# A two-layer local-attention kernel: first tiles cut to their needed queries, narrower V products, the norm offset as an operation of its own, and new orders

## The chip, the cores and the metric

The kernel runs on the 8 cores of one Trainium2 chip. No core talks to another. The metric is the device time in microseconds (us) of the slowest core. Before the change it is 149.0 us, the median of 3 runs (148.83 to 149.07).

## The reference, cut to what matters

```python
xn = _layernorm(x)                        # x: 4 sequences of 1024 tokens, 128 features
s  = _L0_attn_ref(xn, Wqkv, Wout)         # 16 heads of 8, blocks of 32 tokens, causal in the block, rotary
g  = _silu(_L0_ffn_ref(xn, ...))          # two layers, below
x  = x + s * g

def _layer(x, wqkv, qs, ksc, wo, lg, lb, w1, b1, w2, b2):
    qkv = shift_token(x) @ wqkv           # 8 heads of 64
    q, k = l2norm(q) * qs, l2norm(k) * ksc
    q, k = rotary_xpos(q, k)
    o = local_attention(q, k, v)          # windows of 64, each query sees its window and the one before
    x = x + o @ wo
    h = shift_token(x)
    h = (h - mu) / jnp.sqrt(var + 1e-05) * lg + lb
    a, g = jnp.split(h @ w1 + b1, 2, axis=-1)        # HID = 341
    return x + (a * gelu(g)) @ w2 + b2
```

A layer needs for a token its own window and the one before it, so of a core's own half sequence two layers reach 132 tokens back. Those tokens are computed too, as a lead-in that is not returned.

## The kernel before, in words

A core works on 640 tokens, five tiles of 128. The features lie across the 128 partitions, the tokens along the free dimension. The work of one core is written as steps, and four tables of names (PE_STEPS, ACT_STEPS, DVE_STEPS, POOL_STEPS) give for each engine the order in which it issues them. Each engine runs its list strictly in that order; semaphores say when a step may start. Tables named B_... give the PSUM bank of each step, and `take` makes TensorE wait until the readers of the bank's last content are done. So a step can wait for data, for a bank, or for whatever stands ahead of it on its engine.

The parts are these. A numbered step such as `scores:5` belongs to tile 5 of the stream, where tiles 0 to 4 are layer 0 and tiles 5 to 9 layer 1.

- Start: `n_centre`, `n_variance`, `n_scale` are the input norm in three chunks; `warm` steps are matmuls of a constant that keep TensorE at work until the first projection can start.
- Block attention, steps `a_...`, five tiles: `a_project`, `a_values` (the V product, L525), `a_scores` (L503), `a_turn`, `a_output`, `a_out_turn`, `a_out_project`. `a_spread` (VectorE, L976) reads the V product and masks it by head.
- Layer attention, ten tiles: `q_project`, `k_project`, `v_project` (L568 to L588) are three fp32r matmuls of 512 columns each, on a high and a low part of the input (`input_high`, `input_low`) and of the weights (`wqkv_high`, `wqkv_low`). `q_square`, `q_sum`, `norm_floor`, `norm_log`, `norm_inverse` make the norms, `q_multiply` (L1013) the rotary products, `q_add` and `q_scale` (GpSimd) the rest, the same for k. `q_turn` and `k_turn` transpose four blocks of 128x128; `scores` (L606) adds the mask and 16 products; `maxima` and `subtract` (L1044, L1052) are the softmax's first half, in two groups of heads; `p_turn`, `exps`, `values` (L634), `normalise` (L1062), `o_turn`, `o_copy`, `output` (L657) finish. V of the window before comes through VB, which SyncE copies from V by DMA (L438, L441).
- Feed-forward, six chunks: `f_centre`, `f_square`, `f_variance`, `f_logarithm`, `f_inverse` make the norm, `f_scale` (L1092) writes `fx`, and `f_ups` multiplies it by `w1`. The norm's scale was put into `w1` by `w1_scale` (ScalarE, L766), its offset into the bias by `f_bias` (TensorE, L666, 6 one-column matmuls a layer, 12 records) and `f_bias_add` (VectorE, L947). `f_gate` is the gelu, `f_hidden` the product, `f_down` and `f_add` the end. The gelu and the exponential need different ScalarE tables; the program loads one at each switch, 10 times.
- End: `gate_product`, `gate_tanh`, `gate` and the store.

All fp32 matmuls show in the profile as two records, so 16 products are 32 records.

Of the kernel before, what the change touches and what calls it, by code (L numbers as in the profile page):

```python
# [106 lines left out]
B_FSTAT = (7, 7, 5, 2, 6, 1)
B_FUP = (3, 5, 6, 0, 5, 4, 0, 6, 3, 2, 6, 7, 0, 1, 6, 0, 1, 2)
B_FY = (6, 7, 3, 0, 6, 0)
B_FBIAS = (1, 4)  # L110
# [6 lines left out]
    a_project:7 v_project:0 q_project:1 k_project:1 a_project:8 a_project:9 f_bias:0 q_project:2 q_project:3
    v_project:1 k_project:2 q_turn:0 f_bias:1 a_project:10 k_turn:0 k_project:3 a_project:11 q_project:4 k_turn:1
    k_project:4 q_turn:1 scores:0 v_project:2 v_project:3 q_turn:2 scores:1 q_turn:3 k_turn:2 p_turn:0 p_turn:1
    a_values:1 k_turn:3 values:0 scores:2 scores:3 o_turn:0 p_turn:2 p_turn:3 output:0 values:1 p_turn:4  # L120
    v_project:4 a_scores:0 k_turn:4 p_turn:5 p_turn:6 o_turn:1 values:2 output:1 p_turn:7 q_turn:4 a_turn:0
    f_centre:0 values:3 f_variance:0 o_turn:2 scores:4 o_turn:3 output:2 f_ups:0 f_ups:1 f_ups:2 a_scores:1
    output:3 f_down:0 p_turn:8 a_output:0 f_centre:1 a_scores:2 f_variance:1 p_turn:9 k_project:5 q_project:5
    q_project:6 values:4 a_out_turn:0 v_project:5 k_project:6 f_ups:3 f_ups:4 o_turn:4 a_turn:1 f_ups:5 a_values:2
    k_turn:5 q_turn:5 output:4 scores:5 f_centre:2 f_down:1 f_variance:2 a_turn:2 a_values:3 a_output:1 k_turn:6
    k_project:7 q_turn:6 q_project:7 f_ups:6 f_ups:7 f_ups:8 v_project:6 scores:6 p_turn:10 p_turn:11 f_down:2
    k_project:8 q_project:8 v_project:7 values:5 a_out_turn:1 p_turn:12 p_turn:13 v_project:8 k_turn:7 q_project:9
    values:6 q_turn:7 k_project:9 o_turn:5 scores:7 a_output:2 k_turn:8 output:5 o_turn:6 q_turn:8 v_project:9
    output:6 k_turn:9 scores:8 f_centre:3 q_turn:9 p_turn:14 p_turn:15 f_variance:3 scores:9 p_turn:16 p_turn:17
    values:7 f_ups:9 f_ups:10 f_ups:11 o_turn:7 values:8 output:7 p_turn:18 p_turn:19 o_turn:8 a_values:4 values:9  # L130
    a_scores:3 output:8 o_turn:9 a_out_project:0 a_out_project:1 a_scores:4 f_centre:4 a_out_turn:2 output:9
# [10 lines left out]
    wqkv_high:4 wqkv_high:5 q_copy:2 q_copy:3 exps:0 exps:1 k_copy:2 k_copy:3 w1_scale:0 norm_floor:4 w1_scale:1
    v_copy:3 norm_log:4 norm_inverse:4 o_copy:0 exps:2 exps:3 exps:4 v_copy:4 exps:5 k_copy:4 o_copy:1 exps:6
    exps:7 f_square:0 q_copy:4 f_logarithm:0 f_inverse:0 a_exps:0 o_copy:2 f_gate:0 o_copy:3 f_gate:1 f_gate:2
    exps:8 f_square:1 f_logarithm:1 f_inverse:1 exps:9 k_square:5 q_square:5 q_square:6 norm_floor:5 norm_log:5
    k_square:6 v_copy:5 norm_inverse:5 f_gate:3 norm_floor:6 o_copy:4 a_out_turned:0 f_gate:4 f_gate:5 k_copy:5
# [1152 lines left out]
```

## Time and profile before

| | |
|---|---|
| median of 3 runs | 149.0 us (148.83 to 149.07) |
| the profiled execution | 148.94 us, its span on the slowest core (core 5) 147.1 us |
| spans of all cores | 144.1 to 147.1 us |
| busy on core 5 | PE 137.2 us (93%), DVE 118.6 (81%), ACT 92.5 (63%), POOL 61.7 (42%) |
| chain that ended last, by engine | PE 62%, DVE 19%, issue 9%, ACT 5%, DMA 2% |
| instructions | 4668, of them 1735 matmul records |

PE is TensorE, DVE VectorE, ACT ScalarE, POOL GpSimd, SP SyncE. A busy share says how long an engine had an instruction under way; matmuls overlap, so the length of a step on PE is read from the start of its first matmul to the start of the next step's. The chain is followed back from the last instruction, at each step to what released it. "Issue" is time in which the engine waited for nothing that the profile shows.

### The profile page before, as it was taken

What the parts mean: (1) busy time and instruction counts of PE and PEld (TensorE: products, weight loads), DVE (VectorE), ACT (ScalarE), POOL (GpSimd) and SP (SyncE); (2) the same over time, 40 slices, a digit from 0 to 9 for tenths busy, and PEclk for the clock granted to TensorE, in tenths of its full rate; (3) what the DMA queues carried; (4) which work ended last, traced back from release to release, by engine and by line L of the source; (5) the groups of instructions that cost most, each with busy time, mean ns of one, the idle gap of its engine ahead of it and who ended that gap; (6) DMA issues with size and microseconds to landing.
All of it is one profiled execution on the core that took longest, in us unless ns stands there. A gap on an engine that the chain in (4) does not pass through costs nothing.

```text
span 147.1 us, 4668 instructions; the slowest of 8 cores (144.1 to 147.1 us)
## 1 busy us (share of the span) xinstructions
PE 137.2 (93%) x1735; PEld 114.7 (78%) x1735; DVE 118.6 (81%) x258; ACT 92.5 (63%) x202; POOL 61.7 (42%) x67
## 2 busy tenths in 40 slices
PE   4899799899999999999999999999999999999980
PEld 4796678487788889888787898867888898887860
DVE  3075977999999995779998799999997856765774
ACT  3255829478877465773668849968564579048750
POOL 2054795978995650000057641964882000000000
PEclk9999959999999999999999999999999999999999
DMA  2899994030102131000003000204201000000001
GB/s 40 239 295 319 292 325 104 0 72 2 38 4 56 25 72 36 4 0 4 2 0 77 0 7 0 66 14 94 52 2 41 0 4 0 4 0 4 2 22 53
DMA packets 5733, 8.74 MB, mean 59 GB/s; under 512 B 656, under 2 KB 2832, under 8 KB 5712
## 3 DMA queue, kind: packets, MB, share of 16 engines
q1 hardware_dynamic: 5712, 8.45, 21.2%
q8 instruction: 14, 0.23, 0.7%
q14 instruction: 7, 0.06, 0.1%
HBM read 5.64 MB, written 0.28 MB: 40 GB/s over the span
## 4 chain that ended last, share of the span: by engine, by line
PE 62%; DVE 19%; issue 9%; ACT 5%; DMA 2%; DVEq 1%; SPq 0%; ACTq 0%
PE ps L463 48%; PE ps L472 14%; DMA x_in<-in_xT 2%; DVE R L1113 2%; DVE nt L1026 2%; DVE qsin L1019 2%; ACT L726 2%; DVE ksin L1040 2%; DVE prob L1057 1%; DVE qcos L1021 1%; DVE kcos L1042 1%; DVE hid L1104 1%; ACT gel L884 1%; ACT sq L799 1%; DVE vexp L981 1%
## 5 line engine op out<-in xcount | busy, mean ns | idle before, releaser
L463 PE MATMUL ps<-wqkv,lsplit 128*128 128x512 f32 x90 | 26.5, 421 | 0.8 <-DVE lsplit L1009 0.5
L1206 POOL TENSOR_TENSOR kr<-kcos,ksin 128x512 f32<-128x512 f32 x10 | 12.8, 1282 | 31.3 <-DVE kcos L1042 31.3
L463 PEld LDWEIGHTS ps<-wqkv,lsplit 128*128 128x128 f32 x90 | 15.8, 192 | 4.9 <-issue 1.6
L853 ACT ACTIVATE pT<-ps 128x512 f32<-128x512 f32 x20 | 11.3, 595 | 9.8 <-PE ps L472 7.0
L1194 POOL TENSOR_TENSOR qr<-qcos,qsin 128x512 f32<-128x512 f32 x10 | 12.8, 1278 | 7.0 <-DVE qcos L1021 7.0
L1048 DVE TENSOR_REDUCE smax<-ps 128x4 f32<-128x512 f32 x20 | 13.0, 680 | 2.2 <-PE ps L463 2.2
L726 ACT ACT_TABLE_LOAD x10 | 12.8, 1283 | 0.9 <-PEq L1291 0.7
L463 PE MATMUL ps<-fx,w 128*128 128x256 f32 (+7 forms) x72 | 13.0, 327 | 0.2 <-DVE R L1113 0.2
L1057 DVE TENSOR_TENSOR prob<-ps,smax 128x512 f32<-128x512 f32 x20 | 13.0, 680 | 0.1
L463 PEld LDWEIGHTS ps<-VB,pT 128*64 128x64 f32 x160 | 10.1, 137 | 2.6 <-issue 2.5
L463 PEld LDWEIGHTS ps<-fx,w 128*128 128x128 f32 (+1 forms) x72 | 10.6, 178 | 1.7 <-issue 0.5
L463 PE MATMUL ps<-VB,pT 128*64 128x65 f32 x160 | 11.4, 224 | 0.2 <-DVE pA L971 0.2
L463 PE MATMUL ps<-V,pT 128*64 128x65 f32 x160 | 11.5, 224 | 0.0
L463 PE MATMUL ps<-oT,wo 128*128 128x128 f32 x80 | 11.1, 282 | 0.2 <-ACT oT L858 0.2
L472 PE MATMUL ps<-const,prob 128*128 128x128 f32 x80 | 10.9, 275 | 0.2 <-DVE prob L1057 0.2
L1211 POOL TENSOR_TENSOR kr<-kr,rnorm 128x512 f32<-128x512 f32 x10 | 10.4, 1044 | 1.3 <-ACT rnorm L822 1.1
L463 PEld LDWEIGHTS ps<-oT,wo 128*128 128x128 f32 x80 | 9.7, 191 | 1.4 <-issue 1.1
L1199 POOL TENSOR_TENSOR qr<-qr,rnorm 128x512 f32<-128x512 f32 x10 | 10.5, 1054 | 0.5 <-ACT rnorm L822 0.4
L463 PE MATMUL ps<-kT,qT 64*64 64x128 f32 x320 | 10.5, 269 | 0.0
L463 PE MATMUL ps<-mean_w 128*128 128x128 f32 x36 | 8.2, 410 | 2.0 <-DVE mean_w L915 2.0
L463 PEld LDWEIGHTS ps<-V,pT 128*64 128x64 f32 x160 | 10.1, 137 | 0.0
L463 PEld LDWEIGHTS ps<-kT,qT 64*64 64x64 f32 x320 | 9.4, 133 | 0.7
(118 smaller groups left out, 325.1 us busy)
## 6 DMA issues: line engine op xcount, KB each, us to landing
VB<-V SPq DMA_DIRECT2D x19, 130.0 KB, 2.3
wqkv_in<-in_wqkv SPq DMA_DIRECT2D x6, 256.0 KB, 6.1
w_in<-in_w SPq DMA_DIRECT2D x1, 682.0 KB, 10.8
ltab<-in_ltab SPq DMA_DIRECT2D x2, 320.0 KB, 6.3
arot<-in_arot SPq DMA_DIRECT2D x1, 640.0 KB, 9.7
wo<-in_wo SPq DMA_DIRECT2D x1, 512.0 KB, 11.9
awt<-in_awt SPq DMA_DIRECT2D x1, 384.0 KB, 7.4
w<-in_w SPq DMA_DIRECT2D x1, 384.0 KB, 12.7
```

What stands on the lines that cost most here:

```text
L463: return nc.tensor.matmul(out_, l, r, start=start, stop=stop, skip_group_check=True)
L472: return nc.tensor.matmul(out_, in_, unit, is_transpose=True, start=True, stop=True, skip_group_check=True)
L726: act.add_instruction(mybir.InstLoadActFuncSet(name=nc.get_next_instruction_name(), engine=mybir.EngineType.Activation, act_func_set_id=wh ...
L853: nc.scalar.activation(pT[:, grp, :], ps[:, B_PT[n], :], ACT.Exp).then_inc(l_exp[grp], 1)
L1019: v.tensor_tensor(qsin[:].rearrange("p (h s d) -> p h s d", h=HEADS, s=2), turned_halves(ps[:, B_Q[i], :]), row_halves(L, 1, m), ALU.mult)
L1026: v.tensor_reduce(nt[:, i % 2, 0:HEADS], hd(sq[:, 0, :]), AX_X, ALU.add).then_inc(l_qsum, 1)
L1048: v.tensor_reduce(smax[:, i % 2, PAIRS * grp:PAIRS * (grp + 1)], ps[:, B_S[2 * i + grp], :].rearrange("p (s k) -> p s k", s=PAIRS), AX_X, ...
L1057: v.tensor_tensor(prob[:, i % 2, grp, :].rearrange("p (s k) -> p s k", s=PAIRS), ps[:, B_S[2 * i + grp], :].rearrange("p (s k) -> p s k", ...
L1194: g.tensor_tensor(qr[:, i % 2, :], qcos[:], qsin[:], ALU.add).then_inc(l_qadd, 1)
L1199: g.tensor_tensor(hd(qr[:, i % 2, :]), hd(qr[:, i % 2, :]), rnorm[:, i % 2, 0:HEADS].unsqueeze(2).broadcast_to([P, HEADS, HD]), ALU.mult). ...
L1206: g.tensor_tensor(kr[:, i % 2, :], kcos[:], ksin[:], ALU.add).then_inc(l_kadd, 1)
L1211: g.tensor_tensor(hd(kr[:, i % 2, :]), hd(kr[:, i % 2, :]), rnorm[:, i % 2, HEADS:2 * HEADS].unsqueeze(2).broadcast_to([P, HEADS, HD]), AL ...
```

## The change

Six things change, all in one kernel file.

1. NARROW = {0: 64, 5: 32}. In the first tile of each layer only the last 64 (layer 0) or 32 (layer 1) rows are later used as queries. These two tiles compute only those queries, and lay the heads in 2 or 4 groups across the partitions, so every query operation of the tile runs on 256 or 128 columns and not on 512. The keys and values of the tiles stay whole.
2. The query projection of these two tiles is one fp32 matmul for each group, straight from the input R and the unsplit weights wqkv_in.
3. `values` of these tiles reads V alone; the three VB copies for them are gone, and the zeroing of VB and kT.
4. `a_values` makes for each 32 partitions only the 32 columns that they need (the heads are reordered in the weights); `a_spread` broadcasts them. `a_scores` uses a 32x32 mask product for each quadrant and goes through the quadrants in another order.
5. `w1_scale`, `f_bias` and `f_bias_add` are gone. A new ScalarE step `f_move` computes fh = fx * scale + offset for each of the six chunks, between `f_scale` and `f_ups`.
6. The four order tables, the bank tables and the number of `warm` steps (18 before, 19 now) are new.

```diff
+NARROW = {0: P // 2, TILES: P // 4}
...
+        def q_groups(i):
+            return P // q_rows(i)
...
             def q_project(i):
                 take(B_Q[i], (l_qsq, i + 1), (l_qmul, i + 1))
-                project(i, 0, B_Q[i], l_q)
+                if i in NARROW:
...
+                    for r, rows in enumerate(group_rows(i)):
+                        last = mm(ps[rows, B_Q[i], 0:w], R[2 * L][:, P - q_rows(i):P], wqkv_in[:, w * r:w * r + w])
...
             def scores(i):
...
+                if i in NARROW:
...
+                    for c in range(nc_):
+                        for r, rows in enumerate(group_rows(i)):
+                            for grp in range(2):
+                                last = mm(ps[rows, B_S[2 * i + grp], c * P:(c + 1) * P],
+                                          qT[half[grp], i % 2, c, n * r:n * r + n],
+                                          kT[half[grp], r * nc_ + c, m * P + WIN:m * P + WIN + P], False, True)
...
             def values(i):
...
+                if i in NARROW:
...
+                                last = mm(ps[rows, B_O[i], at * OW:(at + 1) * OW],
+                                          pT[:, par, c * P + rows.start:c * P + rows.stop],
+                                          V[:, i % 3, h * OW:(h + 1) * OW])
...
             def a_values(t):
...
-                        last = mm(ps[32 * r:32 * r + 32, B_AV[t], P * n:P * n + P],
-                                  tile(X, t)[:, 32 * b:32 * b + 32], awv)
+                        last = mm(ps[32 * r:32 * r + 32, B_AV[t], w * n:w * n + w],
+                                  tile(X, t)[:, 32 * b:32 * b + 32], awv[:, w * r:w * r + w])
...
+            def f_move(f):
+                L, w = f // NCH, FCHUNKS[f // NCH][f % NCH][1]
+                act.wait_ge(vecs_in, 16)
+                act.wait_ge(f_scaled, f + 1)
+                wait(act, f_up, NPART * (f - 1))
+                nc.scalar.activation(fh[:, f % 2, 0:w], fx[:, f % 2, 0:w], ACT.Identity, bias=vecs[:, L, 1:2],
+                                     scale=vecs[:, L, 0:1]).then_inc(f_moved, 1)
...
             def f_ups(n):
-                pe.wait_ge(w1_made, L + 1)
-                pe.wait_ge(f_scaled, f + 1)
+                pe.wait_ge(w1_loaded, 16)
+                pe.wait_ge(f_moved, f + 1)
```

Since the order tables are rows of names, three places of the change are shown as the engines issue them. In these rows the number before the names is the line of the file, then stand the operation, output<-inputs and its shape, and xN for repeats.

TensorE, from the products of the first tile's scores (`scores:0`) to its `values:0`. kT,qT are score products, const,prob the `p_turn`, awt,X the `a_values`, V,pT and VB,pT the `values`. Before:

```order
L463 MATMUL ps<-kT,qT 64x128 x16
L463 MATMUL ps<-wqkv,lsplit 128x512 x6
L472 MATMUL ps<-const,qr 128x128 x4
L463 MATMUL ps<-lmask,ident_bf 64x512 x4
L463 MATMUL ps<-kT,qT 64x128 x16
L472 MATMUL ps<-const,qr 128x128 x4
L472 MATMUL ps<-const,kr 128x128 x4
L472 MATMUL ps<-const,prob 128x128 x8
L463 MATMUL ps<-awt,X 32x128 x16
L472 MATMUL ps<-const,kr 128x128 x4
L463 MATMUL ps<-VB,pT 64x65
L463 MATMUL ps<-V,pT 64x65
```

After:

```order
L497 MATMUL ps<-kT,qT 64x128 x8
L497 MATMUL ps<-X,awt 128x256
L497 MATMUL ps<-wqkv,lsplit 128x512 x3
L497 MATMUL ps<-awt,X 32x32 x16
L497 MATMUL ps<-wqkv,lsplit 128x512 x3
L506 MATMUL ps<-const,prob 128x128 x2
L497 MATMUL ps<-lmask,ident_bf 64x512 x4
L497 MATMUL ps<-kT,qT 64x128 x16
L506 MATMUL ps<-const,prob 128x128 x2
L506 MATMUL ps<-const,qr 128x128 x8
L506 MATMUL ps<-const,kr 128x128 x4
L497 MATMUL ps<-V,pT 64x65 x8
```

The first tile's scores and values are 8 products and not 16, its two transposes of the softmax 2 blocks and not 4, the 16 V products write 32 columns and not 128, and the narrow `values` reads V alone.

VectorE, from the two low parts of the weights to the second chunk of the input norm. Before:

```order
L944 TENSOR_TENSOR wqkv<-wqkv_in,wqkv 128x512 x2
L1026 TENSOR_REDUCE nt<-sq 128x8
L1031 TENSOR_REDUCE nt<-sq 128x8
L1019 TENSOR_TENSOR qsin<-ps,lrot 128x512
L1021 TENSOR_TENSOR qcos<-ps,lrot 128x512
L1040 TENSOR_TENSOR ksin<-ps,lrot 128x512
L1042 TENSOR_TENSOR kcos<-ps,lrot 128x512
L930 TENSOR_TENSOR X<-sq,ps 128x256
L944 TENSOR_TENSOR wqkv<-wqkv_in,wqkv 128x512
```

After:

```order
L1005 TENSOR_TENSOR wqkv<-wqkv_in,wqkv 128x512 x2
L1072 TENSOR_TENSOR qsin<-ps,lrot0 128x256
L1074 TENSOR_TENSOR qcos<-ps,lrot0 128x256
L1084 TENSOR_REDUCE nt<-sq 128x8
L1093 TENSOR_TENSOR ksin<-ps,lrot0 128x512
L1095 TENSOR_TENSOR kcos<-ps,lrot0 128x512
L1005 TENSOR_TENSOR wqkv<-wqkv_in,wqkv 128x512
L1079 TENSOR_REDUCE nt<-sq 128x4
L991 TENSOR_TENSOR X<-sq0,ps 128x256
```

The first tile's query operations are half as wide, and the third weight part moved ahead of the norm's second chunk.

ScalarE, the norms of the last two feed-forward chunks up to the first gelu. Before:

```order
L870 ACTIVATE fsq<-ps,floor 128x256
L865 ACTIVATE fsq<-ps 128x128
L875 ACTIVATE fsq<-fsq 128x256
L870 ACTIVATE fsq<-ps,floor 128x128
L875 ACTIVATE fsq<-fsq 128x128
L726 ACT_TABLE_LOAD
L884 ACTIVATE gel<-ps,bias 128x256 x2
```

After:

```order
L937 ACTIVATE fh<-fx,vecs 128x256
L925 ACTIVATE fsq<-ps,floor 128x128
L836 ACTIVATE pTA<-ps 128x512
L847 ACTIVATE A_OUT<-ps 128x128
L930 ACTIVATE fsq<-fsq 128x128
L786 ACT_TABLE_LOAD
L953 ACTIVATE tanh<-R 128x160
L937 ACTIVATE fh<-fx,vecs 128x128
L947 ACTIVATE gel<-ps,vecs 128x256 x2
```

Two `f_move` (fh<-fx,vecs) stand between the norm and the gelu, one on each side of the table load; ScalarE keeps 10 table loads.

## Rows read from the trace of the kernel before

**Rows 1.** Spans and mean granted TensorE clock of three cores.

```profile
core 4: 144.2 us, clock 1.000
core 5: 147.1 us, clock 0.988
core 6: 145.8 us, clock 1.000
```

**Rows 2.** The page: granted clock in 40 slices (tenths); chain by engine.

```profile
PEclk9999959999999999999999999999999999999999
...
PE 62%; DVE 19%; issue 9%; ACT 5%; DMA 2%; DVEq 1%; SPq 0%; ACTq 0%
```

**Rows 3.** Windows: stretch, its length, busy us of PE, PEld, DVE, ACT, POOL; clock.

```profile
20.00:30.00 10.00, 9.35 (x46) 7.12 (x45) 8.28 (x18) 5.81 (x14) 8.47 (x10) 0.93 0.34 113
30.00:40.00 10.00, 10.00 (x119) 8.04 (x119) 10.00 (x21) 7.97 (x20) 8.75 (x9) 1.00 0.18 41
40.00:50.00 10.00, 10.00 (x202) 8.76 (x196) 9.67 (x18) 7.30 (x15) 7.48 (x9) 1.00 0.14 31
70.00:80.00 10.00, 9.55 (x91) 7.64 (x93) 9.31 (x19) 7.59 (x18) 4.55 (x4) 1.00 0.12 27
```

**Rows 4.** Chain that ended last, in order: start us, us, what.

```profile
28.52 0.95 PE ps L463 x3
...
61.65 3.06 PE ps L463 x20
...
73.86 0.60 DVE ksin L1040
...
109.14 0.70 PE ps L463 x3
```

**Rows 5.** Timeline of PE, 43 to 52 us: start, us, line, operation, names, shapes.

```profile
42.99 0.66 PE L472 MATMUL ps<-const,kr 128*128 128x128 f32 x4
43.58 0.27 PE L463 MATMUL ps<-VB,pT 128*64 128x65 f32 x1
...
44.66 0.41 PE L463 MATMUL ps<-lmask,ident_bf 64*64 64x512 bf16 x4
...
45.78 0.39 PE L463 MATMUL ps<-lmask,ident_bf 64*64 64x512 bf16 x4
...
46.97 0.66 PE L472 MATMUL ps<-const,on 128*128 128x128 f32 x4
47.46 1.04 PE L472 MATMUL ps<-const,prob 128*128 128x128 f32 x8
```

**Rows 6.** Timeline of PE, 28 to 43 us.

```profile
29.86 1.33 PE L463 MATMUL ps<-vecs,w_in 128*128 128x1 f32 x12
31.05 0.67 PE L463 MATMUL ps<-X,awt 128*128 128x256 f32 x2
...
41.98 1.08 PE L463 MATMUL ps<-awt,X 128*32 128x128 f32 x32
```

**Rows 7.** Timeline of PE, one row of the start and one of the end.

```profile
6.42 5.12 PE L463 MATMUL ps<-mean_w 128*128 128x128 f32 x24
...
134.29 0.82 PE L463 MATMUL ps<-vexp,pTA 128*32 128x36 f32 x64
```

**Rows 8.** DVE groups by line and shape: count, busy us, mean ns, idle before.

```profile
L1057 DVE TENSOR_TENSOR prob<-ps,smax 128x512 f32<-128x512 f32 x20 | 13.0, 680 | 0.1
...
L939 DVE TENSOR_TENSOR rot<-ps,arot 128x256 f32<-128x256 f32 x8 | 3.1, 414 | 0.9 <-PE ps L463 0.9
...
L1096 DVE TENSOR_TENSOR fx<-ps,fsq 128x128 f32<-128x128 f32 x2 | 0.6, 285 | 0.0
```

**Rows 9.** ACT groups by line and shape.

```profile
L726 ACT ACT_TABLE_LOAD x10 | 12.8, 1283 | 0.9 <-PEq L1291 0.7
...
L884 ACT ACTIVATE gel<-ps,bias 128x256 f32<-128x256 f32 x4 | 1.9, 477 | 0.5 <-PE ps L463 0.4
...
L875 ACT ACTIVATE fsq<-fsq 128x256 f32<-128x256 f32 x2 | 0.9, 428 | 0.0
```

**Rows 10.** Timeline of POOL, its first instruction of layer 1.

```profile
75.13 1.28 POOL L1206 TENSOR_TENSOR kr<-kcos,ksin 128x512 f32<-128x512 f32 x1 [20.57 <-DVE kcos L1042]
```

More of the change, by code:

```diff
@@ L117 @@
[L117 to L131, printed above, removed]
@@ L132 @@
-    a_turn:3 a_turn:4 f_variance:4 f_centre:5 f_down:3 f_variance:5 a_output:3 a_output:4 f_ups:12 f_ups:13
-    f_ups:14 f_ups:15 f_ups:16 f_ups:17 f_down:4 a_out_turn:3 a_out_project:2 f_down:5 a_out_turn:4
-    a_out_project:3 a_out_project:4
+    warm:12 warm:13 warm:14 warm:15 warm:16 warm:17 warm:18 k_project:0 q_project:0 n_centre:1 n_centre:2
+    n_variance:1 n_variance:2 a_project:0 a_project:1 a_project:2 a_values:0 a_project:3 a_project:4 a_project:5
+    a_project:6 a_project:7 q_project:1 k_project:1 k_project:2 q_project:2 q_project:3 a_project:8 k_project:3
@@ new lines @@
+    q_turn:0 v_project:0 v_project:1 k_turn:0 a_project:9 a_project:10 q_turn:1 v_project:2 k_project:4 k_turn:1
+    scores:0 a_project:11 v_project:3 a_values:1 q_project:4 p_turn:0 scores:1 p_turn:1 q_turn:2 q_turn:3 k_turn:2
+    values:0 v_project:4 k_turn:3 scores:2 o_turn:0 scores:3 p_turn:2 k_turn:4 p_turn:3 output:0 values:1 q_turn:4
+    p_turn:4 p_turn:5 o_turn:1 scores:4 a_scores:0 values:2 output:1 p_turn:6 p_turn:7 o_turn:2 f_centre:0
+    a_turn:0 values:3 f_variance:0 a_output:0 output:2 o_turn:3 a_scores:1 f_ups:0 f_ups:1 f_ups:2 output:3
@@ new lines @@
+    a_scores:2 p_turn:8 a_out_turn:0 p_turn:9 f_down:0 f_centre:1 values:4 q_project:5 f_variance:1 k_project:5
+    q_project:6 a_turn:1 k_project:6 o_turn:4 f_ups:3 f_ups:4 output:4 f_ups:5 q_turn:5 f_centre:2 a_values:2
+    a_values:3 f_down:1 f_variance:2 k_turn:5 a_output:1 v_project:5 v_project:6 scores:5 q_project:7 k_turn:6
+    k_project:7 q_turn:6 f_ups:6 f_ups:7 f_ups:8 a_out_turn:1 scores:6 p_turn:10 k_project:8 f_down:2 a_turn:2
+    q_project:8 p_turn:11 a_out_project:0 v_project:7 p_turn:12 p_turn:13 values:5 k_project:9 v_project:8
@@ new lines @@
+    values:6 q_turn:7 k_turn:7 q_project:9 v_project:9 scores:7 o_turn:5 a_output:2 q_turn:8 k_turn:8 o_turn:6
+    output:5 scores:8 output:6 a_values:4 q_turn:9 k_turn:9 p_turn:14 p_turn:15 p_turn:16 scores:9 f_centre:3
+    values:7 p_turn:17 f_variance:3 p_turn:18 o_turn:7 values:8 p_turn:19 output:7 values:9 f_ups:9 o_turn:8
+    f_ups:10 f_ups:11 a_scores:3 output:8 o_turn:9 f_down:3 f_centre:4 output:9 a_scores:4 f_variance:4 f_centre:5
+    a_turn:3 a_out_project:1 f_variance:5 a_turn:4 a_output:3 a_out_turn:2 f_ups:12 a_output:4 f_ups:13 f_ups:14
@@ L135 @@
+    f_ups:15 f_ups:16 f_ups:17 f_down:4 a_out_turn:3 a_out_project:2 f_down:5 a_out_turn:4 a_out_project:3
+    a_out_project:4
 """
@@ L142 @@
[L142 to L146, printed above, removed]
@@ L826, in v_copy @@
                 wait(act, l_o, i - 2)
-                if i >= 2:
+                if i >= 3 and i - 2 not in NARROW:
                     act.wait_ge(v_prev[(i - 2) % 3], values_ready(i - 2))
@@ L1253, in shape_constants @@
     tabs = np.stack([cos * scale * 8, sin * scale * 8, cos / scale, sin / scale]).astype(f)
-    c["ltab"] = np.ascontiguousarray(tabs.reshape(4, TILES, P, HD).transpose(2, 0, 1, 3).reshape(P, 4, TILES * HD))
+    ltab = np.zeros((P, 4, TILES + 1, HD), f)
+    ltab[:, :, 0:TILES] = tabs.reshape(4, TILES, P, HD).transpose(2, 0, 1, 3)
+    for layer, rows in enumerate(NARROW.values()):
+        ltab[:, 0:2, TILES * layer] = tabs[0:2, P - rows + p % rows].transpose(1, 0, 2)
+    c["ltab"] = ltab.reshape(P, 4, (TILES + 1) * HD)
     return c
```

363 lines of the change are left out of this document (203 added, 160 removed).

## The prediction

> **What bounds the kernel now.** I read the spans of the cores first, then the chain of waits, then the busy time by stretches, and last the timeline of TensorE step by step. The slowest core is 5 with 147.1 us, where core 4 needs 144.2 [rows 1]; core 5 also has a slice of the clock line at half speed, between 18 and 22 us [rows 2]. By engine the chain is 62% PE and 19% DVE [rows 2]. It has three kinds of stretch. Up to 28.5 us it goes through loads, ScalarE and VectorE, and DVE is busy 8.28 of 10 us in 20 to 30, so it also has gaps [rows 3]. From 28.52 to 64.7 us it names nothing but PE [rows 4], but DVE is full in 30 to 40 and busy 9.67 of 10 in 40 to 50 [rows 3], so PE has the bound with DVE close behind. Between 65 and 99 us, where layer 1 begins, it is mostly DVE; one of its pieces stands in [rows 4], and DVE is busy 9.31 of 10 us in 70 to 80 [rows 3]. After 99 us it is PE again to nearly the end. So work taken from PE counts in the second and last stretch, work taken from DVE in the first and third, and a cut in one alone soon meets the other. This change cuts both.
>
> **The prices.** The length of a PE step is the distance between starts in the timeline. One `f_bias` takes 31.05 - 29.86 = 1.19 us; `a_values` of a whole tile 42.99 - 41.98 = 1.01 [rows 5, 6]; `values` 44.66 - 43.58 = 1.08; `scores` 45.78 - 44.66 = 1.12; four transposes 47.46 - 46.97 = 0.49, so 0.12 each [rows 5]. A projection is 0.70 [rows 4]. On DVE an operation of 512 columns takes 680 ns, of 256 columns 414, of 128 columns 285 [rows 8]; a narrow tile saves 0.27 us for each in layer 0 and 0.39 in layer 1.
>
> `values:0` and `scores:0` have half their products, two or four at a time as before: 0.54 and 0.56 saved. For tile 5 the products go four or eight at a time, which the trace does not show for these steps. Between a quarter of the old step and half of it, I take 0.33 left of each: `values` already overlaps pairs and `a_values` already runs on quarters of the array. So `values:5` saves 0.75 and `scores:5` 0.79. `q_project:5` lies between 0.2 and the old 0.70; I take 0.3, so 0.4 saved.
>
> The V product of 32 columns is not in the trace. The nearest row is `a_output`, also 32 records a tile on quarters of the array, with 36 columns: 64 records in 0.82 us, 0.41 a tile [rows 7]. The other end is no gain, 1.01. I take 0.41, since shape and count are the same; each whole tile saves 0.6. The Trainium skill speaks against this: TensorEngine Tiling (Array Packing), section Instruction Overhead, says that a matmul of one column takes as long as one of 60, about 60 cycles, and not to take the tiling factor from a dimension that is already small. By that an estimate is 32 times 25 ns, 0.80 us a tile, and the change would save 1.6 us less in all. The row of `a_output`, at 13 ns a record, does not agree.
>
> **Stage by stage.**
>
> (a) Up to 28.5 us. `f_bias:0` goes (1.19 on PE). On DVE two products and one sum of tile 0 shrink (3 times 0.27, 0.8). The order puts the projections of tiles 1 to 3 in a row, ahead of `v_project:0`, and may fill some of DVE's 1.7 us of gaps [rows 3]. Against it, 14 `warm` steps and not 12 now stand between the first variance and the first projection; 12 of them take 5.12 us [rows 7], so two cost up to 0.85. Bounds: 0 (0.8 less 0.85) and 2.8 (0.8 + 1.19 + 1.7 less 0.85). I take 1.8, above the middle, because on DVE the saved work and the filled gaps lie on the same chain.
>
> (b) 28.5 to 64.8 us. PE loses `f_bias:1` 1.19, eight transposes 0.98, `scores:0` 0.56, `values:0` 0.54, `a_values:1` 0.6: 3.9 us. DVE loses five operations of 256 columns: 1.3 us. Bounds 1.3 and 3.9; I take 3.0, nearer PE, which the chain names throughout.
>
> (c) 64.8 to 99 us. DVE loses eight operations at 0.39: 3.1 us. PE loses nine transposes 1.1, `scores:5`, `values:5` and `q_project:5` 1.9, `a_values:2` and `:3` 1.2: 4.2 us. Three `f_move` are added, each between `f_scale` and `f_ups`: the gelu on 256 columns takes 0.48 us and a plain activation 0.43 [rows 9], so about 0.5 each, 1.5 in all if no other PE work stands between. In the new order table there is other PE work: between `f_variance:0` and `f_ups:0` stand `a_output:0`, `output:2`, `o_turn:3` and `a_scores:1`. Bounds 1.6 (DVE's 3.1 less 1.5) and 4.2; I take 3.0.
>
> (d) After 99 us. PE loses `a_values:4` 0.6 and three transposes 0.4; three `f_move` are added. Bounds -0.5 and 1.0; I take 0.7, since `a_output` and `a_out_turn` stand in the wait of the last chunks.
>
> What else moves costs nothing by these covers. Three VB copies go, nobody waits for the rest longer. SP's wait for `q_project:0` before the second layer's weights falls where that load was waiting anyway. The second pair of layer tables moves on POOL behind the keys and queries of layer 0, where POOL had 20.57 us of nothing to do [rows 10]; without that cover `a_expand` would hold the block attention. ScalarE loses `w1_scale` and half-tiles and gains six `f_move`, about even.
>
> (e) The new order as such: new waits for banks and queue neighbours, and the two narrow projections each put TensorE into another array shape and back. A `scores` followed by a transpose takes 46.97 - 45.78 = 1.19, one followed by `scores` 1.12 [rows 5], so a change of shape costs some 0.07 us. I take 0.5 lost; bounds 0 and 1.5.
>
> Sum: 1.8 + 3.0 + 3.0 + 0.7 - 0.5 = 8.0 us. The profiled execution took 148.94 us, 147.1 of it the span, and lies 0.06 us under the median of 149.0, so I predict 148.94 - 8.0 = 140.9, say **141.0 us**. All lower bounds together give 148.94 - 0.9 = 148.0, all upper ones 148.94 - 11.9 = 137.0.
>
> **The rivals.**
>
> 1. VectorE becomes the bound. For it: it is full in 30 to 50 us [rows 3] and the change takes three times less from it there than from PE. Then (b) gives 1.3 and (c) 1.6: 3.1 less, 144.1 us. Against it: the chain names PE in all of (b), and after 50 us DVE has room. Chance 0.18.
> 2. TensorE's clock. Core 5 fell to half speed once [rows 2] and stands 2.9 us behind core 4 [rows 1]. With less TensorE work between DVE's waits in (c), one more fall on the slowest core could cost as much: 143.9 us. Against it: in 70 to 80 us PE is 9.55 of 10 busy at full clock [rows 3]. Chance 0.10.
> 3. The 32-column V products stay bound by their instructions, as `values` is with 32 records in 1.08 us [rows 5]: four times 0.6 lost, 143.4 us. The Trainium skill's rule above (TensorEngine Tiling) points this way; by its figure it would be 142.6. The `a_output` row speaks against. Chance 0.06.
> 4. The change doesn't do what it says: the four groups of tile 5 run two at a time. Then `values:5` and `scores:5` take half and not a third of the old step and `q_project:5` saves nothing, 0.8 lost, and the wait for it delays DVE by as much again: 142.6 us. Chance 0.06.
> 5. Slower: ScalarE's queue. It runs in order, and `f_move` waits there for VectorE's `f_scale`, while the table load behind it, which could run under `f_ups` before, now comes after. The price is up to 0.48 + 1.28 us a chunk [rows 9], 1.76, six times 10.6: 148.94 - 8.0 + 10.6 = 151.5 us. It decides from 1.33 us a chunk, 8.0 over six. For it: every chunk has a load between its norm and its gelu. Against it: other steps stand between in PE's order, and ACT is busy 7.59 of 10 us at most in these stretches [rows 3]. Chance 0.07.
>
> **How the numbers follow.** The forecast has 0.50, the rivals 0.47, and 0.03 is left for better than 138, where the fall of the clock goes too. The range goes from 138.0 (upper bounds, with the order's loss) to 145.5, past rivals 1 to 4 and 1.4 us more for two of them together. Only rival 5 ends slower. Faster by over 0.2%, which is about what a measurement of this kernel can tell from no change, has 0.92, within 0.2% 0.02, slower 0.06.
>
> **What would show it.** In the profile after: `a_values` of a whole tile 0.4 us and not 1.0; `values:5` and `scores:5` near 0.35; PE's busy sum some 10 us lower; the chain still PE in the middle; `f_ups` released by other PE work and not by `f_move`. If (b) is wrong, the chain there names DVE or POOL. If rival 5 holds, ACT waits for `fx` and PE for `fh` ahead of most chunks. A time above 145.5 would mean that the orders lose more than the narrow tiles give.

## The result: 140.6 us, and the profile after

The changed kernel takes 140.58 us (median of 4 runs, 140.38 to 141.28) against 148.98 (148.83 to 149.07): ratio 0.945 [0.942, 0.948]. The forecast was 141.0. The profiled execution took 140.66 us, its span 138.9 on core 3.

Spans and granted clock of three cores, which answer to [rows 1]:

```profile
core 1: 136.4 us, clock 0.994
core 3: 138.9 us, clock 0.983
core 6: 134.9 us, clock 0.977
```

The page's busy sums, clock line and chain by engine, which answer to [rows 2]:

```profile
PE 126.8 (91%) x1690; PEld 103.5 (75%) x1690; DVE 110.8 (80%) x252; ACT 90.3 (65%) x206; POOL 59.2 (43%) x67
...
PEclk9999969999999999999999999999999999999998
...
PE 75%; DVE 8%; issue 5%; ACT 4%; POOL 3%; DMA 2%; SPq 0%; DVEq 0%; ACTq 0%; POOLq 0%
```

TensorE has 10.4 us less to do (137.2 before), the chain is 75% PE and not 62%, and the span is 8.2 us shorter. DVE fell from 19% of the chain to 8%. A slice at a lower clock is still there.

The same four stretches as in [rows 3], with the same columns:

```profile
20.00:30.00 10.00, 10.00 (x45) 7.67 (x44) 8.65 (x18) 7.47 (x20) 7.75 (x8) 0.92 0.32 107
30.00:40.00 10.00, 9.63 (x141) 7.22 (x141) 10.00 (x21) 8.70 (x23) 9.51 (x10) 1.00 0.16 39
40.00:50.00 10.00, 9.99 (x182) 8.53 (x182) 9.18 (x19) 5.70 (x13) 9.84 (x12) 1.00 0.25 56
70.00:80.00 10.00, 9.58 (x143) 7.92 (x142) 9.19 (x18) 8.65 (x23) 5.22 (x5) 1.00 0.01 2
```

DVE is still full from 30 to 40 us, but only there. GpSimd is now nearly as busy, 9.51 and 9.84 of 10 us from 30 to 50 us (8.75 and 7.48 before); no run tests what it holds up there. The narrow steps stand in the timeline of PE:

```profile
34.34 0.46 PE L497 MATMUL ps<-awt,X 128*32 128x32 f32 x32
34.73 0.97 PE L497 MATMUL ps<-wqkv,lsplit 128*128 128x512 f32 x3
...
66.47 0.43 PE L497 MATMUL ps<-wqkv_in,R 128*32 128x128 f32 x8
66.82 0.70 PE L497 MATMUL ps<-fsq,mean_w 128*128 128x256 f32 x2
...
80.37 0.25 PE L497 MATMUL ps<-lmask,ident_bf 64*32 64x128 bf16 x8
80.42 0.43 PE L497 MATMUL ps<-kT,qT 64*32 64x128 f32 x16
...
91.94 0.44 PE L497 MATMUL ps<-V,pT 128*32 128x65 f32 x16
92.30 0.97 PE L497 MATMUL ps<-wqkv,lsplit 128*128 128x512 f32 x3
```

From start to start, `a_values` of a whole tile takes 34.73 - 34.34 = 0.39 us, `q_project:5` 0.35, `values:5` 0.36. `scores:5` takes 0.48, but to the end of its last product, since a wait follows it (`lsplit` in the list below); measured so, `a_values` takes 0.46 and `values:5` 0.44. On ScalarE, the groups of `f_move` by shape (count, busy, mean ns, idle before):

```profile
L937 ACT ACTIVATE fh<-fx,vecs 128x256 f32<-128x256 f32 x2 | 1.2, 596 | 0.1
L937 ACT ACTIVATE fh<-fx,vecs 128x128 f32<-128x128 f32 x2 | 1.0, 487 | 0.6 <-DVE fx L1161 0.6
```

And PE's waits, the longest of the list behind the start of the program:

```profile
PE ps L497 <- DVE kcos L1095: 0.7, 1, 0.7
PE ps L497 <- DVE pA L1022: 0.7, 1, 0.7
PE ps L497 <- DVE lsplit L1061: 0.6, 1, 0.6
PE ps L497 <- DVE qcos L1074: 0.4, 1, 0.4
PE ps L497 <- ACT kT L900: 0.4, 1, 0.4
```

No line names `fh`: on this core `f_ups` was never seen to wait for `f_move`. Where the time came from is read from the start of a step that stands in both kernels. Its place in the order is not always the same, so a stage's end is good to about 1 us.

| step | before, core 5 | after, core 3 | gained so far |
|---|---|---|---|
| scores:0 | 35.49 | 32.35 | 3.1 |
| output:3 | 65.28 | 60.91 | 4.4 |
| p_turn:12 | 99.04 | 90.97 | 8.1 |
| last a_out_project | 142.62 | 134.40 | 8.2 |

Core 3 also comes to `a_project:0`, the first projection of the block attention, 0.5 us later than core 5 did (16.66 and 16.13 us). Counted from there the four gains are 3.7, 4.9, 8.6 and 8.8 us.

### The profile page after: what moved, and what is told of

The parts are those of the page before. It is cut to its first block, busy times and chain, and to the rows that moved or that the text cites. A ratio compares the mean times of both kernels' runs of the same rounds, so it can differ in the third digit from the quotient of the medians.

```text
span 138.9 us, 4574 instructions; the slowest of 8 cores (134.9 to 138.9 us)
## 1 busy us (share of the span) xinstructions
PE 126.8 (91%) x1690; PEld 103.5 (75%) x1690; DVE 110.8 (80%) x252; ACT 90.3 (65%) x206; POOL 59.2 (43%) x67
## 4 chain that ended last, share of the span: by engine, by line
PE 75%; DVE 8%; issue 5%; ACT 4%; POOL 3%; DMA 2%; SPq 0%; DVEq 0%; ACTq 0%; POOLq 0%
PE ps L497 59%; PE ps L506 16%; DMA x_in<-in_xT 2%; DVE lsplit L1061 1%; DVE R L1179 1%; POOL kr L1275 1%; ACT gel L947 1%; DVE nt L1084 1%; POOL qr L1263 1%; DVE kcos L1095 1%; DVE ksin L1093 1%; POOL kr L1280 1%; DVE hid L1170 1%; DVE A_OUT L1195 1%; DVE vexp L1032 1%
## 5 line engine op out<-in xcount | busy, mean ns | idle before, releaser
L1263 POOL TENSOR_TENSOR qr<-qcos,qsin 128x512 f32<-128x512 f32 (+2 forms) x10 | 11.4, 1144 | 13.4 <-DVE qcos L1074 13.4
L908 ACT ACTIVATE pT<-ps 128x512 f32<-128x512 f32 (+2 forms) x20 | 10.2, 546 | 8.7 <-PE ps L506 6.4
L497 PE MATMUL ps<-fh,w 128*128 128x256 f32 (+7 forms) x72 | 13.3, 328 | 0.1
L1102 DVE TENSOR_REDUCE smax<-ps 128x4 f32<-128x512 f32 (+2 forms) x20 | 11.8, 615 | 0.7 <-PE ps L497 0.7
L1112 DVE TENSOR_TENSOR prob<-ps,smax 128x512 f32<-128x512 f32 (+2 forms) x20 | 11.8, 618 | 0.3
L497 PEld LDWEIGHTS ps<-fh,w 128*128 128x128 f32 (+1 forms) x72 | 10.3, 178 | 1.4 <-issue 0.5
L1269 POOL TENSOR_TENSOR qr<-qr,rnorm 128x512 f32<-128x512 f32 (+2 forms) x10 | 9.6, 957 | 3.3 <-ACT rnorm L876 3.3
L497 PE MATMUL ps<-oT,wo 128*128 128x128 f32 (+2 forms) x80 | 11.0, 280 | 0.0
L1280 POOL TENSOR_TENSOR kr<-kr,rnorm 128x512 f32<-128x512 f32 x10 | 10.4, 1045 | 1.0 <-ACT rnorm L876 0.8
L497 PE MATMUL ps<-V,pT 128*64 128x65 f32 (+1 forms) x160 | 10.3, 225 | 0.0
L497 PE MATMUL ps<-kT,qT 64*64 64x128 f32 (+1 forms) x288 | 9.4, 269 | 0.0
## 6 DMA issues: line engine op xcount, KB each, us to landing
w<-in_w SPq DMA_DIRECT2D x1, 682.0 KB, 11.1
```

The lines of the kernel that those rows point to most:

```text
L497: return nc.tensor.matmul(out_, l, r, start=start, stop=stop, skip_group_check=True)
L908: nc.scalar.activation(pT[:, grp, 0:q_chunks(i) * P], ps[:, B_PT[n], 0:q_chunks(i) * P], ACT.Exp).then_inc(l_exp[grp], 1)
L1102: v.tensor_reduce(smax[:, i % 2, PAIRS * grp:PAIRS * grp + nc_], ps[:, B_S[2 * i + grp], 0:nc_ * P].rearrange("p (s k) -> p s k", s=nc_), ...
L1112: v.tensor_tensor(prob[:, i % 2, grp, 0:nc_ * P].rearrange("p (s k) -> p s k", s=nc_), ps[:, B_S[2 * i + grp], 0:nc_ * P].rearrange("p (s ...
L1263: g.tensor_tensor(qr[:, i % 2, 0:q_width(i)], qcos[:, 0:q_width(i)], qsin[:, 0:q_width(i)], ALU.add).then_inc(l_qadd, 1)
L1269: g.tensor_tensor(q, q, rnorm[:, i % 2, q_norms(i)].unsqueeze(2).broadcast_to([P, q_heads(i), HD]), ALU.mult).then_inc(l_qn, 1)
```

## The experiments

The sum came out, so the question was whether its terms had. My theory: the removed work carries the gain, as priced, and the new order costs a little. The rivals: the order carries it; the clock; ScalarE's queue.

### The parts under the old order, and the order under the old parts

`e_old_order`: the new steps, with the orders and banks of before. `f_bias`, `f_bias_add` and `w1_scale` go out of the tables and `f_move` goes in behind each chunk's norm.

```diff
-    ... f_inverse:2 k_copy:6 ...
+    ... f_inverse:2 k_copy:6 f_move:2 ...
-    ... exps:16 exps:17 ...
+    ... exps:16 exps:17 f_move:3 ...
```

> The five changed parts under the order and bank tables of before (steps that are gone taken out, the six f_move put behind f_inverse). If the removed work carries the gain, as the prediction's terms (b), (c) and (d) say, 6 to 7 us are left: 142 to 143 us. If the new order carries it, 146 to 149 us.

It took 146.49 us, ratio 0.984 [0.980, 0.988]. The theory fell. Without the new order the parts give 2.4 us, with it 8.4. The page and PE's timeline, core 0:

```profile
PE 127.2 (88%) x1688; PEld 103.5 (71%) x1688; DVE 111.7 (77%) x252; ACT 90.8 (63%) x206; POOL 59.1 (41%) x67
...
PEclk9999999999999999999999999999999999999999
...
23.59 0.94 PE L478 MATMUL ps<-wqkv,lsplit 128*128 128x512 f32 x3 [0.67 <-issue]
25.28 2.32 PE L478 MATMUL ps<-wqkv,lsplit 128*128 128x512 f32 x9 [0.75 <-DVE lsplit L1042]
...
29.52 0.67 PE L478 MATMUL ps<-X,awt 128*128 128x256 f32 x2 [1.71 <-DVE qcos L1055]
...
116.53 1.19 PE L478 MATMUL ps<-fh,w 128*128 128x160 f32 x7 [1.70 <-issue]
```

TensorE's busy sum is that of the changed kernel (127.2 and 126.8), and PE's time without an instruction is 145.0 - 127.2 = 17.8 us, where the kernel before had 9.9 and the changed one has 12.1. So of 10 us less on TensorE 7.9 became waits, of which the rows show the longest. (A fall of the clock lengthens the steps of the two others; on core 3, at full clock in this run and before, it is 8.2 us less and 7.4 of waits.) The last one is partly my doing, as ScalarE shows:

```profile
112.29 0.34 ACT L911 ACTIVATE fsq<-fsq 128x160 f32<-128x160 f32 x1
114.94 1.08 ACT L889 ACTIVATE pT<-ps 128x512 f32<-128x512 f32 x2 [2.31 <-PE ps L478]
115.91 0.52 ACT L918 ACTIVATE fh<-fx,vecs 128x160 f32<-128x160 f32 x1
```

`f_move:3` stands behind two `exps` that I had put ahead of it. PE's row names only issue, but `f_ups:9` starts at 116.53, 0.1 us after `f_move:3` ends. So up to 1.7 us is the place that I chose, and by the times what the order and the banks add lies between 4.2 and 5.9. The clock hides more: no core of this run falls (see its clock line), while the slowest core falls near 17 us in the kernel before and in the changed one. A comparison without falls stands at the end of this section.

`e_new_order`: the changed kernel's orders, with tile 5 whole, the V product of 128 columns and the norm offset as a bias. Only tile 0 stays narrow. Tile 5's copies into VB stay out, as in `e_tile5b` below.

```diff
-NARROW = {0: P // 2, TILES: P // 4}
+NARROW = {0: P // 2}
...
-                                  tile(X, t)[:, 32 * b:32 * b + 32], awv[:, w * r:w * r + w])
+                                  tile(X, t)[:, 32 * b:32 * b + 32], awv)
...
-    ... k_project:2 ... a_project:8 ...
+    ... k_project:2 f_bias:0 ... a_project:8 f_bias:1 ...
```

> The other half of the run with the old order: the new order under most of the old work. Tile 5 is whole, the V product has 128 columns, the norm offset is a bias again (12 records on TensorE a layer, a VectorE sum, the scaled weights on ScalarE; no f_move). Only tile 0 stays narrow. If the parts pay only under the new order and the order has no worth of its own, this comes back to 0.9 + 1.1 + 2.0 to 3.0 above the changed kernel, 144.6 to 145.6, and with tile 0 whole it would be near 147 to 149. If the order has a worth of its own of several us, as the 146.5 us of the old order under the new work may say, 141.5 to 143.5. If the new order suits the new work only, 147 or more, as the old order with the old work or worse.

153.02 us, ratio 1.026 [1.020, 1.033]: the third case. With most of the old work the new order is 4.3 us slower than before. So the run shows no worth of the order by itself. What the order loses is less clear. The run is 12.4 us above the changed kernel, and 8.6 of that is what tile 5 costs alone, in part by a bank that I had to give it (`e_tile5b`); six of its cores also fall to half clock near 100 us.

`e_new_pool`: as `e_old_order`, but GpSimd in its new order.

> The new parts under the old orders of TensorE, ScalarE and VectorE and the old banks, but with GpSimd in its new order. If GpSimd's order (the layer tables moved behind the keys and queries of layer 0) carries part of the 5.9 us between the old order and the new, 143 to 145.5. If the three other orders and the banks carry it, 146.0 to 147.0. If the new GpSimd order does not fit the old ones, 147.5 or more.

157.48 us, ratio 1.057 [1.050, 1.064]; no theory gave so much. PE's list of waits begins with

```profile
PE ps L488 <- POOL kr L1262: 8.6, 4, 4.7
```

on core 4: four transposes of keys wait 8.6 us together for GpSimd, which follows an order that the other engines don't. The four tables go together, so the run doesn't tell what GpSimd's order alone is worth.

The clock can be taken out of these comparisons. From the start of `a_project:0` on PE to the end of the span, on the cores that show full clock up to the last 3 us, the traces give:

| kernel | cores | us |
|---|---|---|
| before | 0, 2, 3, 4, 6, 7 | 129.4 to 129.5 |
| `e_before_v32` (below) | 6 | 128.7 |
| `e_old_order` | all | 128.8 to 128.9 |
| changed | 1 | 120.6 |
| `e_tile5b` (below) | 0, 4, 5, 7 | 128.3 to 128.4 |
| `e_new_order` | 6, 7 | 132.5 to 132.6 |

In the old order the five parts thus give 0.7 us, no more than the 32-column V products alone, and in the new order 8.8. Most of the 2.4 us above is a fall that did not come: cores 1 and 5 of the kernel before, which fall once, need 131.0 us. Why no core of `e_old_order` falls stays open. With the 1.7 us of `f_move:3`, the order and the banks bring 6.4 to 8.1 of the 8.8 us. `e_new_order` is 3.0 us slower than before, and its trace has 4.0 us of waits for banks at tile 5, 2.7 of them by the bank that I gave; so a loss that belongs to the order is not shown.

### One part put back at a time

`e_wide_v`: V products of 128 columns again, all else changed; the edit is the second one of `e_new_order`.

> The changed kernel with the V product of the block attention back at 128 columns, all else as changed. By the prediction's price (0.6 us for each of four tiles, two of them where VectorE sets the pace) 1.2 to 2.4 us slower: 141.8 to 143.0 us. If the V product lies beside other work, or if 32 columns cost as much as 128 (rival 3), no difference: 140.4 to 140.9 us.

141.72 us, ratio 0.953 [0.948, 0.957], so 1.1 us more, just under the span that my theory gave and clear of the rivals. In its trace the same step as above:

```profile
34.18 1.08 PE L497 MATMUL ps<-awt,X 128*32 128x128 f32 x32
35.19 0.97 PE L497 MATMUL ps<-wqkv,lsplit 128*128 128x512 f32 x3
```

It takes 1.01 and not 0.39 us, four times 0.6 on TensorE; 1.1 of 2.4 us count.

`e_before_v32`: the kernel before, with only the 32-column products.

> The kernel before with the V product of 32 columns as its only change; order and banks stay. It takes 0.6 us from TensorE in each of four whole tiles, 2.4 us in all. If removed TensorE work pays by itself, 147.0 to 147.9 (the wide product cost 1.1 us in the changed kernel). If the old order turns it into waits, as the run of all parts under the old order may say, 148.5 to 149.2. If the next step then comes earlier and holds VectorE's turn, 149.2 or more.

148.09 us, ratio 0.996 [0.994, 0.999], 0.6 us less. That lies between the theories. The same 2.4 us of TensorE work is worth 0.6 in the old order and 1.1 in the new. The interval of the 0.6 goes from 0.1 to 1.0, so the times hardly tell the two apart; on cores at full clock it is 0.7 and 1.1.

`e_f_bias`: `f_bias`, `f_bias_add` and `w1_scale` back, no `f_move`; the edit is the third one of `e_new_order`.

> The changed kernel with w1_scale, f_bias and f_bias_add back and no f_move. By the prediction f_bias is 2.4 us of TensorE, at least half of it on the path, and six f_move cost under 1 us together: 141.2 to 142.6 us. If f_move holds ScalarE's queue (rival 5, in part), taking it out gains more than f_bias costs: under 140.2 us.

141.44 us, ratio 0.952 [0.948, 0.956]: 0.9 us more, as the theory had it. `f_move` costs less than `f_bias`, against rival 5.

`e_double_move`: each `f_move` issued twice.

```diff
+                for to in (fh2[:, f], fh[:, f % 2]):
+                    last = nc.scalar.activation(to[:, 0:w], fx[:, f % 2, 0:w], ACT.Identity, bias=vecs[:, L, 1:2],
+                                                scale=vecs[:, L, 0:1])
+                last.then_inc(f_moved, 1)
```

> Each f_move is issued twice, first into a tile that nobody reads, then as before, so ScalarE's norm offset costs double: 0.49 to 0.60 us more in each of six chunks, 3.2 us in all. If f_move lies on the path that sets the end in every chunk, 143.6 to 144.0. By the forecast the wait between f_scale and f_ups is filled by other TensorE work in the first four chunks and not in the last two: 141.2 to 141.9. If it is covered everywhere, 140.5 to 140.9.

140.90 us (140.51 to 141.83), ratio 0.948 [0.942, 0.954]: 0.3 us above the changed kernel, at the upper edge of "covered everywhere" and within the spread of the runs. Of 3.2 us more on ScalarE a tenth shows. Rival 5 is out: its 1.33 us a chunk are nowhere. But the cover ends in the fifth chunk: on every core PE now stands 0.4 us ahead of `f_ups:12`, where the changed kernel has no gap.

`e_tile5b`: tile 5 whole again, all else changed. It writes a second bank, for which banks 4 and 5 are taken.

```diff
-NARROW = {0: P // 2, TILES: P // 4}
+NARROW = {0: P // 2}
-B_O = (1, 0, 3, 2, 3, 7, 0, 5, 6, 5)
+B_O = (1, 0, 3, 2, 3, 4, 0, 5, 6, 5)
```

> The changed kernel with tile 5 whole again: its queries are 128 rows on 512 columns, its three VectorE products and its softmax are full width, its scores and values have 32 products each, its norm, scores and transposes go as in any other tile. All else, the new order too, stays. The three copies into VB for this tile stay out, so its first window reads V of another tile's keys under the mask where the old kernel read zeros. By the forecast tile 5 narrow is worth, in the stage from 65 to 99 us, about 3.1 us on VectorE less what TensorE covers: with the shares taken there (VectorE 3.1 and TensorE 3.0 in parallel) 2.0 to 3.0 us, so 142.5 to 143.7. Rival, the order carries the gain and the narrow tile only makes room that is idle: 140.6 to 141.4. Rival, the order was laid out around a short tile 5 and the whole tile now blocks ScalarE and GpSimd behind it: 144 to 147.

149.18 us (10 runs), ratio 1.001 [0.998, 1.004]. This one tile eats the whole gain, 8.6 us and not the 2 to 3 expected. PE's timeline on core 3:

```profile
85.36 0.98 PE L497 MATMUL ps<-wqkv,lsplit 128*128 128x512 f32 x3 [1.25 <-DVE prob L1114]
...
96.37 0.24 PE L497 MATMUL ps<-VB,pT 128*64 128x65 f32 x1 [1.51 <-DVE kcos L1097]
...
98.55 1.72 PE L497 MATMUL ps<-wqkv,lsplit 128*128 128x512 f32 x4 [1.03 <-DVE on L1134]
```

`k_project:7` waits for the softmax of tile 5 that still reads bank 4; `values:5` waits for `k_multiply:8`, which still reads bank 4; `k_project:9` for `normalise:5` in bank 5. That is 3.8 us of waits on PSUM banks on every core, 2.5 of them by the bank that I had to give. After them the clock falls to half (1.2 of 2.4 GHz) between 97 and 103 us on cores 1 and 3; the six others have the same waits and keep it. On cores at full clock the cost is 7.7 us (128.3 and 120.6), so beside the waits some 3.9 are left, against the 2 to 3 expected. So a narrow tile was worth more here than its operations: it also leaves a bank. How much of the 8.6 a better choice of banks would return was not tried. A form with the copies into VB put back (`e_tile5`) has no time, since its orders wait for each other in a circle.

### The clock

In the changed kernel PE's timeline from 13 us on and the clock from 18 to 20 us (columns as in [rows 3]), core 1 and then core 3:

```profile
13.98 1.10 PE L497 MATMUL ps<-sq,mean_w 128*128 128x256 f32 x4 [0.40 <-DVE qcos L1074]
15.77 0.83 PE L497 MATMUL ps<-X,awt 128*128 128x32 f32 x6 [0.69 <-DVE kcos L1095]
...
18.00:20.00 2.00, 2.00 (x10) 1.55 (x9) 2.00 (x8) 1.41 (x5) 0.83 (x3) 1.00 1.05 317
...
14.87 1.10 PE L497 MATMUL ps<-sq,mean_w 128*128 128x256 f32 x4 [0.40 <-DVE qcos L1074]
16.66 0.83 PE L497 MATMUL ps<-X,awt 128*128 128x32 f32 x6 [0.69 <-DVE kcos L1095]
...
18.00:20.00 2.00, 2.00 (x6) 1.54 (x6) 1.99 (x10) 1.89 (x6) 0.88 (x3) 0.53 0.99 294
```

Both cores stand twice, for 0.40 and 0.69 us. Core 3, like 0 and 2, then runs at half clock for some 3.4 us; core 1 does not. From `a_project:0` to `scores:0` it is 14.11 us on core 1 and 15.69 on core 3: a fall costs 1.6 us.

`e_warm` fills the two gaps:

```diff
-    ... n_centre:2 n_variance:1 n_variance:2 a_project:0 ...
+    ... n_centre:2 warm:19 n_variance:1 n_variance:2 warm:20 warm:21 warm:22 a_project:0 ...
```

> The changed kernel with four more warm matmuls: one between n_centre:2 and n_variance:1, three between n_variance:2 and a_project:0, into bank 6. In the changed kernel cores 0, 2 and 3 fall to half clock for about 3.5 us from 17 us on after TensorE stood idle for 0.4 and 0.7 us ahead of these steps, and core 1, which had no such fall, is 1 to 2 us shorter. If the idle times set the fall, the slowest core loses it and the time goes to 139.0 to 140.0. If the fall comes for another cause, or the warm steps delay a_project as much as they save, 140.6 to 141.6. If they only move the fall, 140.4 to 140.9.

138.77 us (138.24 to 139.16), ratio 0.933 [0.929, 0.937]: 1.8 us less than the changed kernel, more than my best case. No core falls at that place, and all eight need 14.1 to 14.2 us from `a_project:0` to `scores:0`. What makes core 1 keep its clock with the same two gaps stays open.

`e_before_warm`: four such matmuls in the kernel before.

```diff
-    ... n_centre:2 n_variance:1 n_variance:2 a_project:0 ...
+    ... n_centre:2 warm:18 n_variance:1 warm:19 n_variance:2 warm:20 warm:21 a_project:0 ...
```

> The kernel before with four more warm matmuls around its n_variance:1 and n_variance:2, where TensorE stood for 0.87 us and cores 1 and 5, its slowest, fell to half clock. If the fall costs the old kernel as much as the changed one (about 1.8 us there), 146.5 to 147.5. If the fall is hidden under VectorE's and GpSimd's work of 20 to 30 us in the old kernel, 148.5 to 149.2. If the warm matmuls delay a_project, 149.2 to 150.5.

147.50 us (147.10 to 148.20), ratio 0.992 [0.990, 0.995], and no fall on any core up to 136 us. The fall is worth 1.2 us there, and 1.5 on a core (131.0 and 129.5 in the table above).

### The wait at the end

`e_warm_bank`: `a_scores:4`, which waits 0.66 us for `a_subtract:3` (pA), gets another bank.

```diff
-B_ASCORE = (7, 3, 3, 2, 2)
+B_ASCORE = (7, 3, 3, 2, 4)
```

> The kernel with four more warm matmuls, and a_scores:4 in bank 4 in place of bank 2. In the changed kernel and with the warm matmuls TensorE stands for 0.66 us ahead of a_scores:4 on every core, late in the program where TensorE has the bound, because a_subtract:3 still reads bank 2; bank 4 was left long before. If that wait counts in full, 138.0 to 138.3. If the last stretch is set by the feed-forward chain behind it and the wait only moves, 138.6 to 139.0. If another step then waits for bank 4, above 139.0.

140.27 us, ratio 0.944 [0.942, 0.946], 1.5 us slower than `e_warm`. `a_scores` takes four banks from its number on, which I had overlooked. So it met the same reader in banks 4 and 5 and, in bank 7, `x_add:9` (R), which reads `output:9`; then `f_centre:5` had to wait in bank 7 for `a_subtract:4` (pA). PE on core 1, and the clock there (columns as in [rows 3]):

```profile
120.44 0.28 PE L477 MATMUL ps<-amask,ident_bf 32*32 32x128 bf16 x16 [0.94 <-DVE R L1130]
...
122.80 0.64 PE L477 MATMUL ps<-R,centre_w 128*128 128x128 f32 x2 [0.97 <-DVE pA L1002]
...
124.00:126.00 2.00, 2.00 (x14) 1.67 (x16) 0.42 (x1) 1.40 (x4) 0.00 (x0) 0.50 0.00 0
```

Two gaps of 0.94 and 0.97 us, and then half clock, on cores 1, 5 and 7. The five others have the same gaps and keep their clock. So a bad bank can cost twice: from `a_project:0` to the end these five need 121.3 us, six of the eight cores of `e_warm` 119.9 to 120.0, and the three that fall 122.5 to 122.6.

`e_warm_swap`: the banks as they were; VectorE makes the reader earlier.

```diff
-    ... x_add:8 a_maxima:3 f_add:3 a_subtract:3 x_add:9 ...
+    ... x_add:8 a_maxima:3 a_subtract:3 f_add:3 x_add:9 ...
```

> The kernel with four more warm matmuls (banks as in the changed kernel), and on VectorE a_subtract:3 ahead of f_add:3 and no longer behind it. The bank run missed: a_scores of a whole tile takes four banks from its number on, so it still met a_subtract:3 in 4 and 5, and f_centre:5 then met a_subtract:4 in 7. Here the reader itself comes 0.79 us earlier, the two pieces of f_add:3. If the 0.66 us wait ahead of a_scores:4 counts in full, 138.0 to 138.3 against 138.77. If x_add:9, which now waits behind both as before, or the feed-forward behind it sets the end, 138.6 to 138.9. If f_add:3 was wanted early, by a bank or a sum that reads it, 139.0 or more.

137.77 us (137.40 to 138.31, 6 runs), ratio 0.927 [0.923, 0.930]: 1.0 us less than `e_warm`. From `a_project:0` to the end six cores need 119.2 to 119.3 us, against 119.9 to 120.0 on six cores of `e_warm`: 0.7, the wait itself. It is gone from PE's timeline:

```profile
118.50 1.05 PE L458 MATMUL ps<-oT,wo 128*128 128x128 f32 x8
119.49 0.27 PE L458 MATMUL ps<-amask,ident_bf 32*32 32x128 bf16 x16
```

With five short edits to the orders, this version beats both kernels, by 11.1 us and 2.8 us.

## Why the time was right and one step was not

- **The prices** held. `a_values` was taken at 0.41 and took 0.39; `values:5` 0.33 and 0.36; `q_project:5` 0.3 and 0.35; `scores:5` 0.33 and 0.48, but to the end of its last product, which makes it longer than the others. Operations of VectorE on 256 and 128 columns take 415 and 276 ns, where 414 and 285 were taken. `f_move` takes 0.49 to 0.60 us, where 0.5 was taken. The Trainium skill's rule (TensorEngine Tiling (Array Packing), Instruction Overhead) of about 60 cycles a matmul would have left 0.80 us for `a_values`, by the prediction's estimate; the trace does not agree, at 12 ns a record of 32 columns. Rival 3 is out.
- **(a) and (b)**: 4.8 forecast to 64.8 us, 4.4 measured at `output:3` (4.9 from `a_project:0` on), with the fall of the clock on both cores. PE held the bound: of VectorE only 30 to 40 us stayed full, and rival 1 did not come.
- **(c)**: 3.0 forecast, 8.1 - 4.4 = 3.7 measured. `f_move` is covered by other TensorE work, as forecast from the order: doubling it costs 0.3 us, and PE has no new gap in the three chunks of this stage.
- **(d)**: 0.7 forecast, 0.1 measured. The new wait ahead of `a_scores:4` stands there, 0.66 us, and was not foreseen; moving one VectorE step took 0.7 to 1.0 us off.
- **(e) is the step that failed.** "The new order as such" was a loss of 0.5 us beside parts that give 8.5. The runs show that the parts alone give 2.4 us, or 0.7 at full clock, and that the new order and banks bring 4.2 to 5.9 of the 8.4, or 6.4 to 8.1 of 8.8 at full clock. The two don't add: most of the old work under the new order gains nothing. By treating each saved TensorE step in (b) and (c) as time on the path, the forecast had the order's part in the wrong terms; the total held because the new order does let the savings through. That is luck in part, since the working priced the order as a loss, and since (c) came out 0.7 above and (d) 0.6 below. For the parts in the old order the same terms had led me to 142 to 143 us; it took 146.49, at most 1.7 of it by my place for `f_move:3`. Which of the four tables or of the banks lets the savings through is not shown.
- **Rival 2**, the clock, did not come: no new fall stands in (c), and the old one near 17 us stayed. Its price of 2.9 us, the difference of two cores, was too high: core 5 of the kernel before also came to `a_project:0` 1.3 us later than core 4 (16.13 and 14.81). A fall measures 1.5 to 1.6 on a core, and 1.8 in the time.
- **Rival 4**: `values:5` at 0.36 us, a third of the old step, says that the groups don't go two at a time.
- Two slips of the working change nothing: in [rows 3] ACT is busy 7.97 us at most and not 7.59 (rival 5), and the upper bounds less the order's loss of 0.5 give 137.5 and not 138.0 for the lower end of the range.

## What to carry to other kernels

When engines run in fixed orders, price a removed step by what stands behind it in the order that it will have: here the same work was worth 2.4 us in one order and 8.4 in another, and 0.7 and 8.8 on cores at full clock. Compare such runs on cores whose clock did not fall, from a step that all of them have. A smaller tile also shortens the time that it holds a PSUM bank: the whole tile brought 3.8 us of waits for banks, though 2.5 of them by the bank chosen for it. Read the gaps of TensorE ahead of each place where the granted clock falls, and try a few idle matmuls there, since four of them were worth 1.8 us.

## What was not expected of the hardware

- On cores 4 to 7 of the changed kernel the granted clock stood between its two levels, for 10 to 12 us:

```profile
24.00:28.00 4.00, 4.00 (x23) 3.41 (x21) 4.00 (x7) 3.69 (x8) 4.00 (x4) 0.81 0.44 102
28.00:32.00 4.00, 3.83 (x62) 2.71 (x61) 3.76 (x11) 3.42 (x10) 4.00 (x5) 0.81 0.14 33
```

  This is core 6. From `a_project:0` to `scores:0` it needs 14.32 us, only 0.2 more than core 1 at full clock. Its mean clock of 0.977 is, with core 4's, the lowest of the eight, and its span the shortest, also because its `a_project:0` starts 1.66 us earlier: the mean clock alone does not tell what is lost.
  The Trainium skill (TensorE: Matmul & The Clock Gate, Part 1) knows such a state: a peak-current limit that takes a whole die to 13/16 of the clock. The trace agrees: all four cores of the one die show 0.81 at the same time, and none of the other.
- An activation with scale and offset from a column, on 256 columns, takes 596 ns, where the gelu took 477 and a plain one 428 [rows 9].
